# Scaling the softmax probabilities after the next unit's maxima instead of before them, in a two-layer attention kernel on eight cores

## The chip, the cores and the metric

One Trainium2 chip. All 8 of its cores run the same program, each on 2 of the 16 sequences. The metric is the device time of the slowest core in microseconds. PE is the tensor engine, DVE the vector engine, ACT the scalar engine, POOL and SP the two others, which only issue DMAs here.

## The reference, cut to what matters

```python
# x: (16, 2048, 1024) fp32; 16 heads of 64; causal
x = x + attn(layernorm(x))      # qkv, rope, softmax(q k^T / 8) v, w_out
x = x + ffn(layernorm(x))       # a 1024x1024 product, its weight built from small factors
# inside attn, for every sequence and head:
scores = einsum('bhtd,bhsd->bhts', q, k) / sqrt(64)
scores = where(causal, scores, -inf)
out    = einsum('bhts,bhsd->bhtd', softmax(scores), v)
```

## The kernel before, in words

After a short setup each core goes through its 2 sequences one after the other. For each it normalises and projects (phase 1), does the attention (phase 2), and then the output projection and the second layer (phase 3). The change is in phase 2.

Phase 2 is cut into units. A unit is one block of 128 queries (tt, from 0 to 15) of one head (hh, 16 of them): 256 units a sequence, in order of tt, and within a tt in order of the head. A unit sees 128(tt+1) keys. These are cut into spans of at most 512 keys: one span for tt 0 to 3, two for 4 to 7, three for 8 to 11, four for 12 to 15. The last 128 columns of the last span hold the causal diagonal and are handled apart. The parts of a unit are so its full spans, what lies ahead of the diagonal in the last span, and the diagonal: 1 to 5 parts.

Each engine has one queue, which it works off in order. The loop at the end of the stage builds all queues. In its step g it adds work of four different units:

1. `stage_b_dve(g-1)`, DVE. First the small chain of unit g-1, four instructions on a few columns: L785, L790, L794, L798. They turn the sums that ACT has left into one factor for each part. Then the scaling: one L815 for each part multiplies the bf16 probabilities (`pt`) by the factor. The chain waits for the last small ACT instruction of unit g-1 (L768).
2. `stage_a(g)`. PE: two score matmuls for each span (L652) into PSUM banks 0 to 3. DVE: one maximum for each full span (L679), the masking of the diagonal (L687), the maximum of the part ahead of it (L695) and of the diagonal (L701), then L708, L713 and L717, which bring the parts' maxima together. ACT: one exponential for each part with its own maximum (L731, L746, L757), and L768, which waits for L717.
3. `stage_c(g-2)`, PE: the products of V with the transposed probabilities of unit g-2 (L878), tt+1 of them. They wait for ACT's copies.
4. `stage_b(g-1)`. PE: tt+1 transposes of 128x128 of the scaled probabilities (L844), span after span into the two PSUM banks 6 and 7 in turn. The transposes of a span wait for L815 of that span, and for the ACT copy that empties the bank. ACT: one copy of each span from PSUM to SBUF (L856).
5. `stage_d(g-3)`, DVE: the result of unit g-3 is taken out of PSUM (L893 for even heads, L902 for odd ones).

So PE's order is: scores(g), V products(g-2), transposes(g-1), scores(g+1), and so on. ACT's order is exponentials(g), L768(g), copies(g-1). Every buffer of phase 2 is there twice, for even and for odd units.

Of the kernel before, what the change touches and what calls it, by code (L numbers as in the profile page):

```python
# [123 lines left out]
def build_nc(NB, T, stop=None, dbg=False):  # L124
# [38 lines left out]
    def sb(stack, name, shape, dt=F32, side="left"):  # L163
        return stack.enter_context(nc.sbuf_tensor(name, shape, dt, side=side))

    with es:
# [150 lines left out]
        def emit_batch(b, out_total):  # L317
# [55 lines left out]
            for tt in range(_tt_lim):  # L373
                par = tt % 2
# [3 lines left out]
                if tt < 2:  # L378
# [7 lines left out]
                      lambda e, par=par, ln=ln: e.activation(  # L386
                          out=sq_junk.ap(), in_=xt_in[par].ap(), func=AF.Square,
                          accum_out=ln.ap()[:, 1:2]),
# [4 lines left out]
                      lambda e, par=par, ln=ln: e.reduce_sum(  # L393
                          ln.ap()[:, 0:1], xt_in[par].ap(), AX.X),
# [19 lines left out]
                      lambda e, par=par, ln=ln: e.activation(  # L414
                          out=xh1[par].ap(), in_=xt_in[par].ap(),
                          func=AF.Identity,
                          bias=ln.ap()[:, 9:10], scale=ln.ap()[:, 7:8]),
# [4 lines left out]
                for half in range(2):  # L422
                    bank = pb[6 + half].ap().bitcast(BF16)
                    for j in range(4):
                        dc = 4 * half + j
                        w = []
                        if j == 0:
                            w = [("s_xhat", nxh),
                                 ("s_xT", xT_base + 2 * tt + half - 1)]
                            if tt == 0:  # L430
# [4 lines left out]
                              lambda e, par=par, dc=dc, bank=bank, j=j:  # L435
# [6 lines left out]
                          lambda e, tt=tt, half=half, bank=bank, xhatT=xhatT:  # L442
# [150 lines left out]
            if stop == "p1b":  # L593
# [11 lines left out]
            mxl = [sb(p23_es, f"mxl{b}_{p}", [128, 32], F32, side="right")  # L605
                   for p in range(2)]
# [16 lines left out]
            units = [(tt, hh) for tt in range(TT) for hh in range(16)]  # L623
            NU = len(units)
            rec = [dict() for _ in range(NU)]
# [149 lines left out]
            def stage_b_dve(i):  # L775
                tt, hh = units[i]
                par, ns, widths = rec[i]["par"], rec[i]["ns"], rec[i]["widths"]
                nmx = rec[i]["nmx"]
                doff = widths[-1] - 128
                ml = mxl[par]  # L780
                wls = [("s_fct", rec[i]["fct"])]
                if i >= 2:
                    wls.append(("s_psc", rec[i - 2]["psc"]))
                S.add("vector",
                      lambda e, ml=ml, nmx=nmx: e.tensor_mul(  # L785
                          ml.ap()[:, 12:12 + nmx], ml.ap()[:, 12:12 + nmx],
                          ml.ap()[:, 18:18 + nmx]),
                      wait=wls, inc="s_chv")
                S.add("vector",
                      lambda e, ml=ml, nmx=nmx: e.reduce_sum(  # L790
                          ml.ap()[:, 26:27], ml.ap()[:, 12:12 + nmx], AX.X),
                      wait=[("s_chv", S.now("s_chv"))], inc="s_chv")
                S.add("vector",
                      lambda e, ml=ml: e.reciprocal(ml.ap()[:, 27:28],  # L794
                                                    ml.ap()[:, 26:27]),
                      wait=[("s_chv", S.now("s_chv"))], inc="s_chv")
                S.add("vector",
                      lambda e, ml=ml, nmx=nmx: e.tensor_scalar(  # L798
                          ml.ap()[:, 18:18 + nmx], ml.ap()[:, 18:18 + nmx],
                          ml.ap()[:, 27:28], None, ALU.mult),  # L800
                      wait=[("s_chv", S.now("s_chv"))], inc="s_lrec")
                rec[i]["lrec"] = S.now("s_lrec")
                psc0 = S.now("s_psc")
                parts = []
                for s_ in range(ns - 1):
                    parts.append((SPW * s_, widths[s_]))
                dbase = SPW * (ns - 1)
                if doff > 0:
                    parts.append((dbase, doff))
                parts.append((dbase + doff, 128))  # L810
                for mi, (po, pw) in enumerate(parts):
                    wt = [("s_lrec", rec[i]["lrec"])] if mi == 0 else []
                    S.add("vector",
                          lambda e, ml=ml, mi=mi, po=po, pw=pw, par=par:
                          e.tensor_scalar(  # L815
                              ptil[par].ap()[:, po:po + pw],
                              ptil[par].ap()[:, po:po + pw],
                              ml.ap()[:, 18 + mi:19 + mi], None, ALU.mult),
                          wait=wt, inc="s_psc")
                rec[i]["psc"] = S.now("s_psc")  # L820
                rec[i]["psc_span"] = [psc0 + s_ + 1 for s_ in range(ns - 1)] \
                    + [psc0 + len(parts)]

            def stage_b(i):
                par, ns, widths = rec[i]["par"], rec[i]["ns"], rec[i]["widths"]
                psc_span = rec[i]["psc_span"]
                ev0 = S.now("s_ptev")
                rec[i]["ev0"] = ev0
                for s_ in range(ns):
                    w_ = widths[s_]  # L830
                    k_ = p2st["stg_ctr"]
                    stg = k_ % 2
                    p2st["stg_ctr"] += 1
                    bank = pb[6 + stg].ap().bitcast(BF16)
                    for j in range(w_ // 128):
                        wt = []
                        if j == 0:
                            wt = [("s_psc", psc_span[s_]),
                                  ("s_ptev", k_ - 1)]
                            if i == 0:  # L840
                                wt.append(("s_xT", nxt_done))
                        S.add("tensor",
                              lambda e, bank=bank, j=j, s_=s_, par=par:
                              e.transpose(  # L844
                                  bank[0:128, 128 * j:128 * j + 128],
                                  ptil[par].ap()[:, SPW * s_ + 128 * j:
                                                 SPW * s_ + 128 * j + 128],
                                  ident.ap()),
                              wait=wt,
                              inc="s_ptT" if j == w_ // 128 - 1 else None)  # L850
                    wt = [("s_ptT", S.now("s_ptT"))]
                    if s_ == 0 and i >= 2:
                        wt.append(("s_pvm", rec[i - 2]["pvm"]))
                    S.add("scalar",
                          lambda e, bank=bank, s_=s_, w_=w_, par=par:
                          e.activation(  # L856
                              out=ptT[par].ap()[:, SPW * s_:SPW * s_ + w_],
                              in_=bank[0:128, 0:w_], func=AF.Copy),
                          wait=wt, inc="s_ptev")
                rec[i]["ptT"] = S.now("s_ptT")  # L860
# [55 lines left out]
            for g in range(NU + 3):  # L916
                if 1 <= g < NU + 1:
                    stage_b_dve(g - 1)
                if g < NU:
                    stage_a(g)  # L920
                if 2 <= g < NU + 2:
                    stage_c(g - 2)
                if 1 <= g < NU + 1:
                    stage_b(g - 1)
                if 3 <= g:
                    stage_d(g - 3)
# [24 lines left out]
            for tt in range(TT):  # L951
                par = tt % 2
# [33 lines left out]
                for fsp in range(2):  # L986
# [9 lines left out]
                      lambda e, par=par, ln=ln: e.activation(  # L996
                          out=sq_junk.ap(), in_=x2b[par].ap(), func=AF.Square,
                          accum_out=ln.ap()[:, 1:2]),
# [3 lines left out]
                      lambda e, par=par, ln=ln: e.reduce_sum(  # L1002
                          ln.ap()[:, 0:1], x2b[par].ap(), AX.X),
# [18 lines left out]
                      lambda e, par=par, ln=ln: e.activation(  # L1022
                          out=xh2[par].ap(), in_=x2b[par].ap(),
                          func=AF.Identity,
                          bias=ln.ap()[:, 9:10], scale=ln.ap()[:, 7:8]),
# [4 lines left out]
                for half2 in range(2):  # L1030
                    bank = pb[2 + half2].ap().bitcast(BF16)
                    for j in range(4):
                        dc = 4 * half2 + j
                        wtr = []
                        if j == 0:
# [3 lines left out]
                              lambda e, par=par, dc=dc, bank=bank, j=j:  # L1039
# [5 lines left out]
                          lambda e, par=par, half2=half2, bank=bank:  # L1045
# [54 lines left out]
        if stop != "setup":  # L1100
            for b in range(NB):
                out_total = emit_batch(b, out_total)
# [74 lines left out]
```

How the kernel before makes its waits and increments, by code:

```python
                def body(e):  # L112
                    for fn, wait, itok in eng_ops:
                        for s, v in wait:
                            e.wait_ge(s, v)
                        instr = fn(e)
                        if itok is not None:
                            instr.then_inc(itok[0], itok[1])
# [5 lines left out]
def build_nc(NB, T, stop=None, dbg=False):  # L124
# [972 lines left out]
                "scb": [[], [], [], []], "oddb": [0, 0]}  # L1097
        out_total = 0
        if stop != "setup":
            for b in range(NB):
                out_total = emit_batch(b, out_total)
        f0, f1 = S.now("s_out0"), S.now("s_out1")
        fd = S.now("s_dbg")
        S.q["gpsimd"].append(
            (lambda e: (e.wait_ge(S.sem("s_out0"), f0),
                        e.wait_ge(S.sem("s_dbg"), fd) if fd else None,
                        e.wait_ge(S.sem("s_out1"), f1))[-1], [], None))
```

## Time and profile before

| | |
|---|---|
| time, median of 3 runs | 4442.52 us (4440.67 to 4453.07) |
| time of the profiled execution | 4441.69 us |
| its span, slowest core | 4440.1 us (8 cores: 4426.0 to 4440.1) |
| busy share of the span | PE 65%, DVE 61%, ACT 42%, POOL 3% |
| instructions | 68,548 |
| mean granted PE clock | 0.637 of full speed |

The span runs from the first to the last instruction. Busy shares are means over all phases. Phase 2 takes two stretches of it, from 665 to 1986 us and from 2795 to 4120 us. In a line of the timeline the first number is the start in us from the span's start, the second how long it took; several instructions of one line that follow each other are one row with their count. PEclk is the granted clock: 1.00 is 2.4 GHz and 0.50 is 1.2 GHz.

### The profile page before, as it was taken

How to read it: one execution, taken by the hardware profiler on the slowest of the kernel's cores; microseconds unless marked ns; L12 is line 12 of the kernel's file. 1: busy time of each engine (PE TensorE's matmuls, PEld its weight loads, DVE VectorE, ACT ScalarE, POOL GpSimd, SP SyncE). 2: the span in 40 equal slices, each digit the busy share in tenths (PEclk: the TensorE clock that was granted, in tenths of full speed). 3: DMA queues.
4: the chain of work that ended last, by engine and by line, in shares of the span. 5: the costliest groups of instructions: out<-in, count | busy, mean ns of one | idle time of the engine just before them, and what ended most of it. 6: DMA issues, size and time to landing. Idle time of an engine off the chain costs nothing.

```text
span 4440.1 us, 68548 instructions; the slowest of 8 cores (4426.0 to 4440.1 us)
## 1 busy us (share of the span) xinstructions
PE 2902.8 (65%) x15058; PEld 1483.8 (33%) x15058; DVE 2708.0 (61%) x9667; ACT 1868.6 (42%) x5448; POOL 149.6 (3%) x292
## 2 busy tenths in 40 slices
PE   3325553567889999886642556246778898888665
PEld 1012241133444555442211224013344445554222
DVE  4355536777777777762224653577777777777322
ACT  0130003455667777761113000244566777777211
POOL 0000000000000000000000000000000000000000
PEclk9997775555555555667775778555555555556777
DMA  0121110000000000001122111000000000000111
GB/s 3 57 71 38 35 65 3 3 3 3 3 3 3 3 3 3 3 12 53 57 81 81 31 36 43 31 3 3 3 3 3 3 3 3 3 3 3 53 57 43
DMA packets 76956, 101.15 MB, mean 23 GB/s; under 512 B 7780, under 2 KB 61172, under 8 KB 75543
## 3 DMA queue, kind: packets, MB, share of 16 engines
q1 hardware_dynamic: 63768, 75.78, 5.6%
q0 software_dynamic: 12800, 20.99, 1.4%
q8 instruction: 147, 2.41, 0.2%
q14 instruction: 241, 1.97, 0.1%
HBM read 75.77 MB, written 16.78 MB: 21 GB/s over the span
## 4 chain that ended last, share of the span: by engine, by line
DVE 32%; PE 31%; issue 15%; ACT 14%; DMA 4%; DVEq 2%; ACTq 0%; SPq 0%; POOL 0%; POOLq 0%
PE pb L652 10%; PE pb L1065 4%; DVE mxl L679 4%; PE pb L844 4%; DVE pt L815 3%; PE pb L570 3%; PE pb L971 3%; ACT pt L731 3%; ACT mxl L768 2%; ACT ptT L856 2%; ACT pt L746 2%; DMA wbf<-wqkvT 2%; PE pb L878 2%; PE pb L510 2%; DVEq L115 2%
## 5 line engine op out<-in xcount | busy, mean ns | idle before, releaser
L844 PE MATMUL pb<-identS,pt 128*128 128x128 bf16 x4352 | 580.5, 295 | 413.6 <-DVE pt L815 219.9
L731 ACT ACTIVATE pt<-pb,mxl 128x512 bf16<-128x512 f32 x768 | 526.0, 686 | 579.2 <-DVE mxl L679 559.8
L878 PE MATMUL pb<-ptT,V 128*64 128x128 bf16 x4352 | 543.1, 304 | 265.9 <-ACT ptT L856 265.7
L652 PE MATMUL pb<-KO,QO 32*128 32x512 bf16 (+3 forms) x1280 | 683.6, 542 | 0.0
L652 PE MATMUL pb<-KE,QE 32*128 32x512 bf16 (+3 forms) x1280 | 678.7, 531 | 0.0
L856 ACT ACTIVATE ptT<-pb 128x512 bf16<-128x512 bf16 (+3 forms) x1280 | 619.2, 525 | 79.7 <-PE pb L844 69.0
L878 PEld LDWEIGHTS pb<-ptT,V 128*64 128x64 bf16 x4352 | 430.9, 162 | 532.3 <-issue 531.8
L844 PEld LDWEIGHTS pb<-identS,pt 128*128 128x128 bf16 x4352 | 382.0, 128 | 589.2 <-issue 570.3
L679 DVE TENSOR_REDUCE mxl<-pb 128x1 f32<-128x512 f32 x768 | 520.5, 688 | 63.8 <-PE pb L652 50.0
L757 ACT ACTIVATE pt<-scd,mxl 128x128 bf16<-128x128 f32 x512 | 201.7, 394 | 795.3 <-DVE mxl L701 795.3
L815 DVE TENSOR_SCALAR pt<-pt,mxl 128x512 bf16<-128x512 bf16 (+3 forms) x1664 | 407.6, 303 | 56.7 <-DVE mxl L798 2.1
L510 PE MATMUL pb<-xhatT,wbb 128*128 128x512 bf16 x1024 | 264.4, 420 | 215.4 <-DVE wbb L485 92.8
L746 ACT ACTIVATE pt<-pb,mxl 128x128 bf16<-128x128 f32 (+2 forms) x384 | 180.4, 470 | 201.9 <-DVE mxl L695 184.5
L104 POOL DMA_DIRECT2D On<-ost x256 | 132.4, 517 | 3676.7 <-DVE ost L902 3661.8
L652 PEld LDWEIGHTS pb<-KE,QE 32*128 32x128 bf16 x1280 | 156.4, 122 | 290.0 <-issue 262.6
L510 PEld LDWEIGHTS pb<-xhatT,wbb 128*128 128x128 bf16 x1024 | 105.2, 106 | 374.1 <-issue 285.3
L996 ACT ACTIVATE sqjS<-x2b 128x1024 bf16<-128x1024 f32 x32 | 33.8, 1057 | 466.3 <-DVE x2b L988 466.3
L652 PEld LDWEIGHTS pb<-KO,QO 32*128 32x128 bf16 x1280 | 162.5, 127 | 200.0 <-issue 188.6
L785 DVE TENSOR_TENSOR mxl<-mxl 128x4 f32<-128x4 f32 (+4 forms) x512 | 83.2, 162 | 157.6 <-ACT mxl L768 157.6
L436 PE MATMUL pb<-identS,xh 128*128 128x128 bf16 x256 | 32.5, 305 | 223.2 <-ACT xh L414 223.2
L1081 DVE TENSOR_TENSOR x3b<-x2b,pb 128x512 f32<-128x512 f32 x64 | 41.1, 684 | 220.7 <-PE pb L1072 220.7
L570 PE MATMUL pb<-wbb,xhatT 128*128 128x256 bf16 x1024 | 134.8, 299 | 61.9 <-DVE wbb L485 61.5
(94 smaller groups left out, 3239.4 us busy)
## 6 DMA issues: line engine op xcount, KB each, us to landing
xtinS<-x SPq DMA_DIRECT2D x64, 512.0 KB, 3.8
wbf<-wqkvT SPq DMA_DIRECT2D x48, 512.0 KB, 4.0
y<-x3b POOLq DMA_DIRECT2D x32, 512.0 KB, 2.9
woF<-woutT SPq DMA_DIRECT2D x8, 1024.0 KB, 5.0
On<-ost POOLq DMA_DIRECT2D x256, 16.0 KB, 1.7
t_th_sin_hi<-th_sin_hi SPq DMA_DIRECT2D x2, 1024.0 KB, 7.1
t_th_sin_lo<-th_sin_lo SPq DMA_DIRECT2D x2, 1024.0 KB, 10.3
t_th_cos_hi<-th_cos_hi SPq DMA_DIRECT2D x2, 1024.0 KB, 14.0
```

The costliest lines, as they stand in the source:

```text
L510: wpar=wpar: e.matmul(pb[2 * ppar + eo][0:128, 0:SPW], wbuf_b[wpar].ap()[:, 256 * dck + 128 * eo: 256 * dck + 128 * eo + 128], xhatT.ap()[ ...
L570: wpar=wpar: e.matmul(pb[4 + vpar][0:128, col:col + 256], xhatT.ap()[:, T * dck + 128 * tt: T * dck + 128 * tt + 128], wbuf_b[wpar].ap()[: ...
L652: tt=tt, Qb=Qb, Kb=Kb, eo=eo: e.matmul(pb[bk][0:128, 0:w_], Qb.ap()[32 * hm:32 * hm + 32, T * jb + 128 * tt: T * jb + 128 * tt + 128], Kb. ...
L679: w_=widths[s_]: e.reduce_max(ml.ap()[:, mi:mi + 1], pb[bk][0:128, 0:w_], AX.X, negate=True),
L731: par=par, mi=mi: e.activation(out=ptil[par].ap()[:, SPW * s_: SPW * s_ + w_], in_=pb[bk][0:128, 0:w_], func=AF.Exp, bias=ml.ap()[:, mi:mi ...
L746: mi=mi, dbase=dbase: e.activation(out=ptil[par].ap()[:, dbase:dbase + doff], in_=pb[lb][0:128, 0:doff], func=AF.Exp, bias=ml.ap()[:, mi:m ...
L757: dbase=dbase, doff=doff: e.activation(out=ptil[par].ap()[:, dbase + doff: dbase + doff + 128], in_=sc_.ap(), func=AF.Exp, bias=ml.ap()[:, ...
L815: e.tensor_scalar(ptil[par].ap()[:, po:po + pw], ptil[par].ap()[:, po:po + pw], ml.ap()[:, 18 + mi:19 + mi], None, ALU.mult),
L844: e.transpose(bank[0:128, 128 * j:128 * j + 128], ptil[par].ap()[:, SPW * s_ + 128 * j: SPW * s_ + 128 * j + 128], ident.ap()),
L856: e.activation(out=ptT[par].ap()[:, SPW * s_:SPW * s_ + w_], in_=bank[0:128, 0:w_], func=AF.Copy),
L878: e.matmul(pb[pvb][0:64, 0:128], Vsb.ap()[:, 1024 * c + 64 * hh: 1024 * c + 64 * hh + 64], ptT[par].ap()[:, 128 * c:128 * c + 128], start= ...
L1065: wcol=wcol: e.matmul(pb[4 + half][0:128, 0:512], xh2T[par].ap()[:, 128 * ic:128 * ic + 128], wmat.ap()[:, wcol:wcol + 512], start=(ic == ...
```

## The change

The function that holds the small chain and the scaling is cut in two. The chain stays where it was. The scaling gets a function of its own, which the loop calls after `stage_a(g)` and `stage_c(g-2)` and ahead of the transposes. Nothing else is changed: no instruction is added or removed, and only DVE's queue has another order. In step g it was chain(g-1), scaling(g-1), maxima(g), L893/L902(g-3); it is now chain(g-1), maxima(g), scaling(g-1), L893/L902(g-3).

```diff
                 rec[i]["lrec"] = S.now("s_lrec")
+
+            def stage_b_scales(i):
+                tt, hh = units[i]
+                par, ns, widths = rec[i]["par"], rec[i]["ns"], rec[i]["widths"]
+                doff = widths[-1] - 128
+                ml = mxl[par]
                 psc0 = S.now("s_psc")
                 parts = []
                 for s_ in range(ns - 1):
...
                 if 2 <= g < NU + 2:
                     stage_c(g - 2)
                 if 1 <= g < NU + 1:
+                    stage_b_scales(g - 1)
                     stage_b(g - 1)
                 if 3 <= g:
                     stage_d(g - 3)
```

## Rows read from the trace of the kernel before

**Rows 1.** Windows with L717 alone (one for each unit); length, busy, PEclk.

```profile
664.90:897.00 232.10, 9.84 (x64) 0.50 0.01 3
897.00:1185.60 288.60, 9.84 (x64) 0.50 0.01 3
1185.60:1547.70 362.10, 9.85 (x64) 0.50 0.01 3
1547.70:1763.30 215.60, 4.92 (x32) 0.53 0.01 3
1763.30:1986.10 222.80, 4.92 (x32) 0.66 0.01 3
2795.10:4120.00 1324.90, 39.36 (x256) 0.53 0.01 3
```

**Rows 2.** Timeline of one step of tt 3: start, duration, engine, line, what.

```profile
870.42 0.16 DVE L785 TENSOR_TENSOR mxl<-mxl 128x2 f32<-128x2 f32 x1 [0.33 <-ACT mxl L768]
...
871.56 0.48 DVE L815 TENSOR_SCALAR pt<-pt,mxl 128x384 bf16<-128x384 bf16 x2
871.96 0.28 DVE L687 SCALAR_TENSOR_TENSOR scd<-pb,negmaskS 128x128 f32<-128x128 f32 x1
...
872.29 0.59 PE L844 MATMUL pb<-identS,pt 128*128 128x128 bf16 x4 [0.68 <-DVE pt L815]
...
873.54 0.15 DVE L717 TENSOR_SCALAR mxl<-mxl 128x1 f32<-128x1 f32 x1
...
874.26 0.16 DVE L785 TENSOR_TENSOR mxl<-mxl 128x2 f32<-128x2 f32 x1 [0.26 <-ACT mxl L768]
```

**Rows 3.** Timeline of one step of tt 7.

```profile
1149.86 1.13 PE L844 MATMUL pb<-identS,pt 128*128 128x128 bf16 x8 [0.15 <-DVE pt L815]
1149.91 0.68 DVE L679 TENSOR_REDUCE mxl<-pb 128x1 f32<-128x512 f32 x1
...
1150.51 0.28 DVE L687 SCALAR_TENSOR_TENSOR scd<-pb,negmaskS 128x128 f32<-128x128 f32 x1
...
1150.92 0.60 PE L652 MATMUL pb<-KE,QE 32*128 32x512 bf16 x1
...
1152.10 0.15 DVE L717 TENSOR_SCALAR mxl<-mxl 128x1 f32<-128x1 f32 x1
...
1153.95 0.75 DVE L815 TENSOR_SCALAR pt<-pt,mxl 128x512 bf16<-128x512 bf16 x3
...
1154.56 1.07 PE L844 MATMUL pb<-identS,pt 128*128 128x128 bf16 x8
```

**Rows 4.** Timeline of one step of tt 11.

```profile
1500.12 0.60 PE L652 MATMUL pb<-KE,QE 32*128 32x512 bf16 x1
...
1501.26 0.69 DVE L679 TENSOR_REDUCE mxl<-pb 128x1 f32<-128x512 f32 x1
...
1502.97 0.29 DVE L687 SCALAR_TENSOR_TENSOR scd<-pb,negmaskS 128x128 f32<-128x128 f32 x1 [0.16 <-PE pb L652]
...
1504.21 1.03 PE L844 MATMUL pb<-identS,pt 128*128 128x128 bf16 x8
...
1504.56 0.15 DVE L717 TENSOR_SCALAR mxl<-mxl 128x1 f32<-128x1 f32 x1
...
1505.02 1.06 ACT L856 ACTIVATE ptT<-pb 128x512 bf16<-128x512 bf16 x2
...
1505.74 0.59 PE L844 MATMUL pb<-identS,pt 128*128 128x128 bf16 x4 [0.49 <-ACT ptT L856]
...
1506.42 0.60 ACT L856 ACTIVATE ptT<-pb 128x512 bf16<-128x512 bf16 x1 [0.34 <-PE pb L844]
```

**Rows 5.** Timeline of one step of tt 15, at half clock.

```profile
1922.28 0.15 DVE L717 TENSOR_SCALAR mxl<-mxl 128x1 f32<-128x1 f32 x1
...
1922.35 1.03 PE L844 MATMUL pb<-identS,pt 128*128 128x128 bf16 x8
...
1930.15 0.15 DVE L717 TENSOR_SCALAR mxl<-mxl 128x1 f32<-128x1 f32 x1
```

## The prediction

> **What bounds the kernel now.** I read the page first. No engine is near full in the mean, so the shares say little, and the time must be read from the stages. The windows come next. L717 stands once in every unit, so the length of a window over its count is the length of a step [rows 1]. The reader is to see that phase 2 of the first sequence (the first five windows) takes 1321 us and that of the second 1325 us, 2646 of the span's 4440 us together, and that a step grows from 3.6 us (tt 0 to 3) over 4.5, 5.7 and 6.7 to 7.0 us. The granted clock is 0.50, the lower of its two levels, up to tt 11, and 0.53 and 0.66 behind that. The phases around are not touched.
>
> Then the timeline, one step in each regime, for which wait comes last. I measure from the start of L717, the end of a unit's maxima.
>
> *tt 3* [rows 2]. DVE closes the ring by itself, with one hop to ACT: L717 to L785 0.72 us (L768 lies between), L785 to L815 1.14, L815 to L687 0.40, L687 to L717 1.58; the sum is 3.84. PE has transposed unit g-1 and gone on to the scores of g+1 while DVE still takes the maxima of g.
>
> *tt 7* [rows 3]. The same ring with one L679 in front: a step of 4.70 (from 1149.86 to 1154.56). The transposes of g-1 start at the same time as the first maximum of g, and the scores of g+1 start 1.06 later, well ahead of L717 (1152.10). They are ready a step before they are wanted. This lead is what I look at below.
>
> *tt 11* [rows 4]. The ring now goes through PE and ACT. From the first score matmul to the first maximum 1.14 us; two more spans, paced by PE, 1.71, so 0.855 each; L687 to L717 1.59; L717 to the first copy 0.46; the copy frees a bank and the third span's transposes start 0.72 later; by tt 3's and tt 7's rate of 0.13 for a transpose (1.06 for 8) four take 0.53, and the next scores start. The sum is 6.15, as the timeline has it (scores at 1500.12, and 0.53 behind 1505.74). The window over tt 8 to 11 has a mean of 5.66, since in its lower tt the last span is shorter. Here the scaling (in the 1.14 us in which DVE has no scores anyway) costs nothing at all.
>
> *tt 15* [rows 5]. PE is all but full: the transposes start 0.07 behind L717, because the V products end only then. The step is 7.87 at half clock.
>
> **What the change does, step by step.** No instruction comes or goes. On DVE the scaling of g-1 moves behind the maxima of g. What it takes off: for tt 0 to 7 the ring of DVE loses L815, 0.40 for two of them in tt 3 [rows 2], and the wait for the end of L798 that only L815 has, which I put at 0.11. For tt 8 and up it takes off nothing, as said. What it puts on: the transposes of g-1 can start only behind L717(g) and the first L815. On PE they stand ahead of the scores of g+1, and the maxima of g+1 need those. So the lead of the scores is gone: DVE finishes maxima, scales, PE transposes, PE makes scores, DVE may start again.
>
> The prices. L815 follows L717 as L893 does now, some 0.14 behind it (my estimate, from gaps of 0.10 to 0.18 in the timeline; 0.15, the length of L717, is between them). From the start of a first 512-wide L815 to the transposes 0.57 (0.61 in tt 7 [rows 3], where the last V product still ends). So transposes start at 0.71 for two spans and more. With one span they wait for all of L815: 0.14 + 0.48 + 0.25 (L815's end 872.04 to 872.29 [rows 2]) = 0.87 in tt 3. Then 0.13 for each transpose, 1.14 from scores to maximum [rows 4].
>
> *tt 3*: 0.87 + 0.52 + 1.14 = 2.53 to L687, + 1.58 = 4.11, against 3.84: +0.27. *tt 7*: 0.71 + 1.06 + 1.14 = 2.91 to L679; the second span's scores come 0.855 behind, 3.77; + 1.59 (1150.51 to 1152.10 [rows 3]) = 5.36, against 4.70: +0.66. *tt 4 to 6*: the second span is short, so L687 follows L679 after DVE's own 0.60 (0.64 in tt 6), and there are fewer transposes; L687 to L717 I put at 1.32, 1.41 and 1.50, 1.59 less 0.09 for every 128 columns that L695 has fewer. Sums 4.42, 4.64, 4.91 against 4.19, 4.36, 4.53 (4.70 less 0.17 a step; the mean of the four is 4.45, the window's 4.51): +0.23, +0.28, +0.38. *tt 2*: one transpose and a quarter of the scores less than tt 3: transposes at 0.83, three of them 0.40, scores 0.93, then 1.49, together 3.65 against 3.67: -0.02. *tt 0 and 1*: PE's way to L687 is 1.4 and 1.8 us, DVE's own 1.75 (0.72 + 1.14 - 0.11), so DVE stays the ring or nearly, and gains what it sheds: -0.28 each (0.11, and 0.17 for a short L815, my estimate beside tt 3's 0.20 apiece). The sum over tt 0 to 7 is +1.22 us; times 16 heads and 2 sequences, **+39 us**.
>
> *tt 8 to 11*: transposes at 0.71, the first copy 0.68 behind them (1505.74 to 1506.42 [rows 4]) at 1.39, instead of 0.46. All that follows is as before: +0.93. Times 4 x 32: **+119 us**.
>
> *tt 12 to 15*: in tt 15 transposes start at 0.71 instead of 0.07 [rows 5]: +0.64. Between 0.93 (tt 11) and 0.64 on a line: 0.86, 0.79, 0.71, 0.64, together 3.0, times 32: **+96 us**.
>
> *The clock*. With 6.15 us in tt 11 and 7.87 in tt 15 a step at half clock would be 6.58, 7.01, 7.44 and 7.87 on a line: 6.79 in the mean of tt 12 and 13, 7.66 in that of 14 and 15. The windows have 6.74 and 6.96 [rows 1], since full clock is granted at times, and that is when PE is fullest. The change puts a pause of about 0.7 us on PE in every unit, just there. If that takes all stretches of full clock away, it costs (0.05 + 0.70) x 32 = 24 a sequence: **+48 us**. If none, 0. The row nearest to the new state is tt 11's, with pauses and 0.50, so I take 48.
>
> By the Trainium skill ("TensorE: Matmul & The Clock Gate", the part on the HAM clock gate) the half clock is the default and sustained activity releases it; the trace agrees, 0.50 in the sparse stages and 0.66 in the fullest [rows 1]. By it too the sum has the 48. The same page (step by step of a matmul) says that matmuls stay in program order and only weight loads are pulled ahead. By that the scores of g+1 can't pass waiting transposes; the trace agrees, the scores of tt 11 stay behind transposes that waited 0.49 for a copy [rows 4].
>
> **Sum**: 39 + 119 + 96 + 48 = 302 us. The profiled execution took 4441.7 and the median is 4442.5, within 1 us of each other, so nothing is to be corrected: 4744 us, 6.8% slower.
>
> **Bounds of the unknown prices.** L717 to L815 0.10 to 0.18 for 450 units: -18 and +18. L815 to transposes 0.50 (0.25, a third of the 0.75 of three [rows 3], and 0.25) to 0.61: -31 and +18. Clock: 0 to 48. The copies: were a second wait for L815 to show in the second bank's transposes (0.25 for each unit from tt 8 on), +64. Nothing excludes a gain but the order of PE's queue. Together 4650 to 4800.
>
> **The rivals.**
>
> *The clock stays.* The pause is added, but full clock comes as often: 254 us, 4696. For it: even in tt 15 now there are pauses between copies and transposes. Against: none at tt 11.
>
> *DVE's ring decides everywhere* (the other side). Were the scores of g+1 not held up, tt 3 would be 3.84 - 0.51, and + 0.15 as L785 now waits for L815 and L893: -0.36; tt 7 likewise (0.66 and 0.11 off, 0.41 put on). About -0.31 for each unit of tt 0 to 7, 256 units: -80 us, and nothing from tt 8 on: 4363. It decides where transposes and scores together are done within DVE's own 1.75 us from L717 to its next maximum. I have 2.53 in tt 3 and 2.91 in tt 7, so it can only hold for tt 0 and 1.
>
> *Every handover costs more than now.* Scaling, transposes, copy, transposes, scores are a chain with no slack, and the second bank's L815 wait shows: 302 + 80, 4825.
>
> *No change.* From tt 8 on the copies would have to be late anyway, by 0.9 us of exponentials. The first copy already follows L768 at once [rows 4], so I see no such slack: 4442.
>
> **How the numbers follow.** Forecast 0.60, clock stays 0.18, dearer handovers 0.12, DVE's ring 0.06, no change 0.04. The range 4650 to 4800 takes in the first two and the bounds, and leaves out about 2 in 10. About 0.3%, 13 us, is what a measurement of this kernel can tell from no change. Faster 0.06, same 0.03, slower 0.91; of "no change" a quarter goes to slower by a little more than that.
>
> **What will show it.** Step lengths by the same windows: tt 0 and 1 shorter by 0.3, tt 2 the same, tt 7 near 5.4, tt 8 to 11 longer by 0.9, tt 15 at 8.5. L815 directly behind L717. PE's transposes (L844) waiting for L815 in all units. L679 waiting for PE (L652) in tt 4 to 7, where it now waits for nobody. Granted clock 0.50 in tt 12 to 15. I am wrong if PE starts the scores of g+1 before L717(g), or if ACT's first copy in tt 11 still comes 0.5 behind L717; and in size if the clock of tt 14 and 15 stays at 0.66.

## The result, and the profile after

| | before | after |
|---|---|---|
| median | 4442.53 us (8 runs, 4438.34 to 4482.90) | 4733.84 us (8 runs, 4730.92 to 4752.31) |
| ratio | | 1.0646, 95% interval 1.0617 to 1.0676 |
| span of the slowest core | 4440.1 us | 4733.0 us |
| mean granted PE clock there | 0.637 | 0.611 |

The change costs 291 us, 6.5%. The forecast was 4744 us (4650 to 4800). In the kernel after, the scaling is L821, the transposes are L850, the copies L862, the V products L884, and L893/L902 are L899/L908; the lines up to L798 have kept their numbers.

The windows over L717 again, cut at the same units as [rows 1] (length, busy and count of L717, PEclk):

```profile
666.00:890.20 224.20, 9.84 (x64) 0.50 0.01 3
890.20:1196.00 305.80, 9.83 (x64) 0.50 0.01 3
1196.00:1622.50 426.50, 9.85 (x64) 0.50 0.01 2
1622.50:1870.50 248.00, 4.92 (x32) 0.50 0.01 2
1870.50:2135.70 265.20, 4.92 (x32) 0.50 0.01 2
2943.60:4412.90 1469.30, 39.35 (x256) 0.50 0.01 3
```

Against [rows 1]: tt 0 to 3 are 8 us shorter, tt 4 to 7 17 longer, tt 8 to 11 64 longer, tt 12 and 13 32, tt 14 and 15 42; the second sequence is 144 longer. 148 and 144 are the whole difference of the two spans, 293 us. And the clock of 0.53 and 0.66 in the last two windows is 0.50 now.

Where the engines wait shows in the costliest groups of the page (busy, mean of one | idle before, and for whom):

```profile
L850 PE MATMUL pb<-identS,pt 128*128 128x128 bf16 x4352 | 594.7, 302 | 852.0 <-DVE pt L821 730.8
L679 DVE TENSOR_REDUCE mxl<-pb 128x1 f32<-128x512 f32 x768 | 530.8, 692 | 569.9 <-PE pb L652 569.8
L862 ACT ACTIVATE ptT<-pb 128x512 bf16<-128x512 bf16 (+3 forms) x1280 | 627.1, 531 | 522.2 <-PE pb L850 516.9
```

The same three groups in the kernel before:

```profile
L844 PE MATMUL pb<-identS,pt 128*128 128x128 bf16 x4352 | 580.5, 295 | 413.6 <-DVE pt L815 219.9
L679 DVE TENSOR_REDUCE mxl<-pb 128x1 f32<-128x512 f32 x768 | 520.5, 688 | 63.8 <-PE pb L652 50.0
L856 ACT ACTIVATE ptT<-pb 128x512 bf16<-128x512 bf16 (+3 forms) x1280 | 619.2, 525 | 79.7 <-PE pb L844 69.0
```

The reader is to see a closed chain: the transposes wait for the scaling (731 us in all, 220 before), the maxima wait for the scores (570 us, 50 before), the copies for the transposes (517 us, 69 before). These are sums of idle time over the whole kernel; how much of it lies on the path that sets the time is read from the steps below.

A step of tt 7, to be held against [rows 3]:

```profile
1148.16 0.15 DVE L717 TENSOR_SCALAR mxl<-mxl 128x1 f32<-128x1 f32 x1
1148.27 0.75 DVE L821 TENSOR_SCALAR pt<-pt,mxl 128x512 bf16<-128x512 bf16 x3
...
1148.87 1.01 PE L850 MATMUL pb<-identS,pt 128*128 128x128 bf16 x8 [1.43 <-DVE pt L821]
...
1149.82 0.60 PE L652 MATMUL pb<-KE,QE 32*128 32x512 bf16 x1
...
1150.96 0.69 DVE L679 TENSOR_REDUCE mxl<-pb 128x1 f32<-128x512 f32 x1 [0.82 <-PE pb L652]
...
1151.81 0.29 DVE L687 SCALAR_TENSOR_TENSOR scd<-pb,negmaskS 128x128 f32<-128x128 f32 x1 [0.16 <-PE pb L652]
...
1153.40 0.15 DVE L717 TENSOR_SCALAR mxl<-mxl 128x1 f32<-128x1 f32 x1
```

Measured from L717: scaling at 0.11, transposes at 0.71, scores at 1.66, first maximum at 2.80, mask at 3.65, next L717 at 5.24. DVE has done its chain by then and stands for 0.82 us. In [rows 3] the scores had started before L717.

A step of tt 11, to be held against [rows 4]:

```profile
1557.87 0.15 DVE L717 TENSOR_SCALAR mxl<-mxl 128x1 f32<-128x1 f32 x1
...
1558.59 1.01 PE L850 MATMUL pb<-identS,pt 128*128 128x128 bf16 x8 [1.00 <-DVE pt L821]
...
1559.33 1.09 ACT L862 ACTIVATE ptT<-pb 128x512 bf16<-128x512 bf16 x2 [0.91 <-PE pb L850]
...
1560.07 0.59 PE L850 MATMUL pb<-identS,pt 128*128 128x128 bf16 x4 [0.47 <-ACT ptT L862]
...
1560.59 0.60 PE L652 MATMUL pb<-KE,QE 32*128 32x512 bf16 x1
...
1561.73 0.69 DVE L679 TENSOR_REDUCE mxl<-pb 128x1 f32<-128x512 f32 x1 [1.60 <-PE pb L652]
```

Transposes 0.72 behind L717, first copy at 1.46 (0.46 before), third span's transposes at 2.20, scores at 2.72. And tt 15, where PE was all but full [rows 5]:

```profile
2059.18 0.15 DVE L717 TENSOR_SCALAR mxl<-mxl 128x1 f32<-128x1 f32 x1
...
2059.89 1.01 PE L850 MATMUL pb<-identS,pt 128*128 128x128 bf16 x8 [0.57 <-DVE pt L821]
...
2061.37 1.07 PE L850 MATMUL pb<-identS,pt 128*128 128x128 bf16 x8 [0.47 <-ACT ptT L862]
```

PE now pauses twice in a step: 0.57 us ahead of the first transposes and 0.47 us for the copy. The step of [rows 5] has the second pause alone:

```profile
1923.85 1.07 PE L844 MATMUL pb<-identS,pt 128*128 128x128 bf16 x8 [0.47 <-ACT ptT L856]
```

### The profile page after: what moved, and what is told of

Read it like the earlier page. It is cut to its first block, busy times and chain, and to the rows that moved or that the text cites. A ratio compares the mean times of both kernels' runs of the same rounds, so it can differ in the third digit from the quotient of the medians.

```text
span 4733.0 us, 68548 instructions; the slowest of 8 cores (4719.3 to 4733.0 us)
## 1 busy us (share of the span) xinstructions
PE 3002.4 (63%) x15058; PEld 1528.3 (32%) x15058; DVE 2663.7 (56%) x9667; ACT 1936.4 (41%) x5448; POOL 149.7 (3%) x292
## 4 chain that ended last, share of the span: by engine, by line
PE 43%; DVE 30%; issue 15%; ACT 6%; DMA 4%; DVEq 2%; ACTq 0%; SPq 0%; POOL 0%; POOLq 0%
PE pb L652 18%; PE pb L850 10%; DVE pt L821 4%; PE pb L1072 4%; ACT ptT L862 3%; DVE scd L687 3%; DVE mxl L701 3%; PE pb L570 3%; PE pb L978 3%; DVE mxl L679 2%; PE pb L510 2%; DMA wbf<-wqkvT 2%; DVE mxl L708 2%; DVE mxl L713 2%; DVEq L115 2%
## 5 line engine op out<-in xcount | busy, mean ns | idle before, releaser
L850 PE MATMUL pb<-identS,pt 128*128 128x128 bf16 x4352 | 594.7, 302 | 852.0 <-DVE pt L821 730.8
L679 DVE TENSOR_REDUCE mxl<-pb 128x1 f32<-128x512 f32 x768 | 530.8, 692 | 569.9 <-PE pb L652 569.8
L862 ACT ACTIVATE ptT<-pb 128x512 bf16<-128x512 bf16 (+3 forms) x1280 | 627.1, 531 | 522.2 <-PE pb L850 516.9
L850 PEld LDWEIGHTS pb<-identS,pt 128*128 128x128 bf16 x4352 | 396.6, 130 | 1042.3 <-issue 1021.0
L652 PE MATMUL pb<-KO,QO 32*128 32x512 bf16 (+3 forms) x1280 | 713.2, 565 | 0.0
L652 PE MATMUL pb<-KE,QE 32*128 32x512 bf16 (+3 forms) x1280 | 708.8, 554 | 0.0
L884 PE MATMUL pb<-ptT,V 128*64 128x128 bf16 x4352 | 566.0, 313 | 24.0 <-ACT ptT L862 17.9
L884 PEld LDWEIGHTS pb<-ptT,V 128*64 128x64 bf16 x4352 | 448.1, 168 | 293.5 <-issue 293.3
L821 DVE TENSOR_SCALAR pt<-pt,mxl 128x512 bf16<-128x512 bf16 (+3 forms) x1664 | 407.6, 303 | 2.5 <-issue 2.1
L687 DVE SCALAR_TENSOR_TENSOR scd<-pb,negmaskS 128x128 f32<-128x128 f32 x512 | 147.0, 287 | 50.6 <-PE pb L652 48.6
L768 ACT ACTIVATE mxl<-mxl 128x4 f32<-128x4 f32 (+4 forms) x512 | 151.2, 295 | 43.2 <-DVE mxl L717 40.3
```

What stands on the lines that cost most here:

```text
L652: tt=tt, Qb=Qb, Kb=Kb, eo=eo: e.matmul(pb[bk][0:128, 0:w_], Qb.ap()[32 * hm:32 * hm + 32, T * jb + 128 * tt: T * jb + 128 * tt + 128], Kb. ...
L679: w_=widths[s_]: e.reduce_max(ml.ap()[:, mi:mi + 1], pb[bk][0:128, 0:w_], AX.X, negate=True),
L687: e.scalar_tensor_tensor(sc_.ap(), pb[lb][0:128, doff:doff + 128], 1.0, negmask.ap(), ALU.mult, ALU.add),
L821: e.tensor_scalar(ptil[par].ap()[:, po:po + pw], ptil[par].ap()[:, po:po + pw], ml.ap()[:, 18 + mi:19 + mi], None, ALU.mult),
L850: e.transpose(bank[0:128, 128 * j:128 * j + 128], ptil[par].ap()[:, SPW * s_ + 128 * j: SPW * s_ + 128 * j + 128], ident.ap()),
L862: e.activation(out=ptT[par].ap()[:, SPW * s_:SPW * s_ + w_], in_=bank[0:128, 0:w_], func=AF.Copy),
```

## The experiments

Steps are medians of the distances from one L717 to the next (L724 where lines have moved) among the 16 units of a tt, in the first sequence. In tt 14 and 15 a kernel can have steps at either clock, and a median then shows the one or the other, so the last row has the mean of tt 15:

| us | before | after | e4 | e1 | e2 | e5 | e10 | e12 | e11 |
|---|---|---|---|---|---|---|---|---|---|
| tt 0 | 3.31 | 2.98 | 3.31 | 2.98 | 3.31 | 2.98 | 2.98 | 3.31 | 2.98 |
| tt 3 | 3.84 | 4.09 | 3.83 | 3.28 | 3.84 | 3.28 | 4.09 | 3.84 | 3.28 |
| tt 7 | 4.70 | 5.25 | 4.83 | 4.39 | 4.70 | 4.12 | 5.24 | 4.70 | 4.12 |
| tt 8 | 5.29 | 6.31 | 5.89 | 4.83 | 5.07 | 4.72 | 5.68 | 5.07 | 4.49 |
| tt 11 | 6.13 | 7.15 | 6.73 | 6.12 | 6.12 | 6.29 | 6.53 | 5.59 | 5.12 |
| tt 13 | 7.02 | 7.76 | 7.34 | 7.02 | 7.02 | 7.69 | 7.07 | 6.25 | 6.25 |
| tt 15 | 7.07 | 8.49 | 8.08 | 7.69 | 6.88 | 8.54 | 7.70 | 6.53 | 6.53 |
| tt 15, mean | 7.13 | 8.51 | 7.77 | 7.13 | 7.08 | 8.55 | 7.18 | 6.74 | 6.55 |

Each experiment was measured beside runs of the kernel before of its own set, and ratios are to these. Their medians lie between 4441.5 and 4444.9 us, so a difference of a few us between kernels of different sets means nothing.

### e1: the scores ahead of the transposes

`stage_a` is cut in two, `stage_s` (PE's scores) and the rest, and the scores of g+1 are queued ahead of the transposes of g-1.

```diff
+            stage_s(0)
             for g in range(NU + 3):
...
                 if 2 <= g < NU + 2:
                     stage_c(g - 2)
+                if g + 1 < NU:
+                    stage_s(g + 1)
                 if 1 <= g < NU + 1:
                     stage_b_scales(g - 1)
                     stage_b(g - 1)
```

> The changed kernel with one more move: on PE the scores of unit g+1 stand ahead of the transposes of unit g-1 (behind the V products of g-2). My theory is that the change lost 291 us because the late scaling makes the transposes late and the next scores are queued behind them. Then this gives all of it back and what DVE sheds on top: tt 0 to 7 fall below the kernel before by about 0.34 us a unit (-87 us), and from tt 8 on DVE's ring (5.3 us in tt 11 against 6.13) or PE's own work (5.6) sets the step, -90 us for tt 8 to 11 and some -30 us behind: 4240 us, 4200 to 4320. Rival 1, the late copies cost whatever PE's order is: tt 8 and up stay as long as in the changed kernel, about 4600 us. Rival 2, every handover is dearer: hardly better than 4734 us.

Measured: 4295.83 us beside 4444.38, ratio 0.9667 (0.9654 to 0.968). A step of tt 7 (L724 is L717, L828 the scaling, L857 the transposes, L653 the scores, L686 the first maximum):

```profile
1088.97 0.60 PE L653 MATMUL pb<-KE,QE 32*128 32x512 bf16 x1
...
1089.10 0.15 DVE L724 TENSOR_SCALAR mxl<-mxl 128x1 f32<-128x1 f32 x1
1089.21 0.75 DVE L828 TENSOR_SCALAR pt<-pt,mxl 128x512 bf16<-128x512 bf16 x3
...
1090.79 1.03 PE L857 MATMUL pb<-identS,pt 128*128 128x128 bf16 x8
...
1091.18 0.69 DVE L686 TENSOR_REDUCE mxl<-pb 128x1 f32<-128x512 f32 x1
```

The scaling is as late as in the changed kernel and the transposes are later still, 1.69 us behind L724 instead of 0.71, and yet the step is 4.39 and not 5.25: the first maximum waits for nobody. So neither late scaling nor late transposes bring the loss by themselves in these stages; what costs is that the scores stand behind them. The time is in the expected range, but from tt 10 on I had asked for too much: the step of tt 11 is 6.12, not 5.3.

### e2: the same on the kernel before

The move of e1, with the scaling where it was.

> The kernel before (scaling ahead of the maxima) with the scores of g+1 ahead of the transposes of g-1 on PE. It is the fourth corner beside before, changed and e1. My theory: tt 0 to 7 are set by DVE's ring and don't move (4.70 us in tt 7); from tt 8 on the scores come earlier and DVE's ring of about 5.6 us in tt 11 (0.72 + 1.14 + 0.85 + 1.29 + 1.59) takes over from 6.13, so -60 to -80 us there and up to -30 behind: 4350 us, 4320 to 4400. The difference of e1 to this one is then what the late scaling is worth when the scores are not held up: about -110 us. If PE's order were of no weight this would be 4443 us.

Measured: 4432.39 us beside 4444.38, ratio 0.9979 (0.9969 to 0.999). Outside the range of 4320 to 4400, and only 12 us below the kernel before. tt 0 to 7 don't move, as expected, and tt 8 falls from 5.29 to 5.07, but tt 11 stays at 6.12, as in e1. There PE is the bound in both, and not DVE: it stands still for 0.47 to 0.49 us of the step, all of it in the middle of its transposes for a copy (see e10). The kernel before has the same pause in its tt 11, 0.49 [rows 4], so there PE alone would hold its step near 6.1 too, and the ring over L717 that the prediction adds up is no longer than that. The late scaling is now worth a gain of 137 us (4432.4 - 4295.8), where with PE's own order it costs 291.

### e3: the change for tt 0 and 1 alone

```diff
                     stage_b_dve(g - 1)
+                    if units[g - 1][0] > 1:
+                        stage_b_scales(g - 1)
...
-                    stage_b_scales(g - 1)
+                    if units[g - 1][0] <= 1:
+                        stage_b_scales(g - 1)
                     stage_b(g - 1)
```

> The change for units of tt 0 and 1 alone; all others scale ahead of the maxima as before. My theory, by the step lengths of the two traces (3.31 to 2.98 us and 3.50 to 3.12): -0.35 us for each of 64 units, so 4443 - 23 = 4420 us. Rival, the shorter steps are paid back at the borders between stages or by a later start of the next ones: 4443 us.

Measured: 4420.49 us beside 4444.38, ratio 0.9946 (0.9934 to 0.9959). The steps of tt 0 and 1 are 2.99 and 3.13, and nothing is paid back at the border.

### e4: PE's part of the change alone

```diff
                         if j == 0:
                             wt = [("s_psc", psc_span[s_]),
                                   ("s_ptev", k_ - 1)]
+                            if s_ == 0 and i + 1 < NU:
+                                wt.append(("s_mx", rec[i + 1]["mxM"]))
```

> The kernel before, DVE's order untouched, but the transposes of unit g-1 also wait for L717 of unit g. It puts PE's part of the change in alone. My theory: transposes start about 0.4 us behind L717 instead of 0.71, so tt 0 to 6 hardly move (tt 3: 0.4 + 0.52 + 1.14 + 1.58 = 3.64, under DVE's 3.84), tt 7 gets 5.05 us, tt 8 to 11 +0.6 to +0.7 us each, tt 12 to 15 +0.35 to +0.6, and the full clock of tt 12 to 15 is mostly lost: 4590 to 4640 us. Rival, the loss comes from DVE's new order itself (late scaling, crowded DVE): 4443 us.

Measured: 4606.65 us beside 4444.38, ratio 1.0365 (1.035 to 1.0381). In tt 11 (L846 is the transposes):

```profile
1499.79 0.15 DVE L717 TENSOR_SCALAR mxl<-mxl 128x1 f32<-128x1 f32 x1
1500.09 1.01 PE L846 MATMUL pb<-identS,pt 128*128 128x128 bf16 x8 [0.59 <-DVE mxl L717]
```

With DVE's queue untouched, transposes 0.30 us behind L717 give a step of 6.73, transposes 0.72 behind it (the change) one of 7.15: 0.42 later, 0.42 longer. In tt 8, 13 and 15 the two kernels are 0.42, 0.42 and 0.41 apart as well. tt 0 to 6 keep their steps and tt 7 is 0.13 longer, less than the 0.35 expected. From tt 8 on what sets the time is when the transposes start; no part of the loss is left there for DVE's new order itself. In tt 0 to 7 that order has a part, since it takes the scaling out of DVE's ring.

### e5 and e6: the V products between the transposes

e5 is e1, with the V products of g-2 behind the second span's transposes of g-1; e6 is the same with early scaling.

```diff
                           wait=wt, inc="s_ptev")
+                    if s_ == min(1, ns - 1):
+                        mid()          # stage_c(g - 2), no longer ahead of the scores
```

> e1 with one more move on PE: the V products of g-2 stand between the second and the third span's transposes of g-1, so that PE has other work while ACT empties the two banks, and the V products no longer stand directly behind transposes whose copies they need. In e1's tt 11 PE paused 0.47 us for a copy, and ACT sat idle 1.64 us before its copies. My theory: PE's pauses are what holds e1 at 6.1 us there, and DVE's ring is 5.3 (6.2 in tt 15). tt 0 to 7 as in e1, tt 9 to 11 5.1, 5.3 and 5.6 us (-40 us in all), tt 12 to 15 0.4 to 0.6 below e1 (-60 us): 4190 us, 4150 to 4250. Rival: PE's own work at half clock, or the copies that ACT makes only behind the exponentials, hold the step at 6.1 whatever the order: 4296 us.

> e5 with the scaling ahead of the maxima, as in the kernel before. It shows what the late scaling is worth once PE no longer holds anything up. My theory: tt 0 to 7 stay as before (DVE's ring with L815 in it), tt 8 and up fall to DVE's ring with the scaling, 5.6 us in tt 11: 4360 us, 4330 to 4410, so that late scaling is worth 150 to 180 us there. Rival, PE has no part in it: 4432 us as in e2.

Measured: e5 4410.41 us beside 4441.53, ratio 0.9933 (0.9917 to 0.995); e6 4564.49, ratio 1.0278 (1.0262 to 1.0293). Both missed: they are slower than the expected ranges, and slower than the rivals too (4296 and 4432). Up to tt 8 e5 is faster than e1 (4.12 against 4.39 in tt 7, where e1's V products wait 0.57 us for their copies), but from tt 12 on it is much slower. In tt 15:

```profile
1893.38 0.69 ACT L738 ACTIVATE pt<-pb,mxl 128x512 bf16<-128x512 f32 x1
...
1894.31 0.58 PE L653 MATMUL pb<-KE,QE 32*128 32x512 bf16 x1 [1.57 <-ACT pt L738]
```

Four spans fill all four score banks. The scores of g+1 must wait until ACT's exponentials of g have emptied the first one, and ACT makes these only behind the copies. In e1 the V products filled this wait; here PE stands for some 1.57 us in each unit of tt 15. The late scaling is again worth a gain, 4564 - 4410 = 154 us.

### e7: a filler in the pause

Four transposes of the identity are put ahead of the first span's transposes in tt 12 to 15. They compute nothing that is used.

```diff
                     bank = pb[6 + stg].ap().bitcast(BF16)
+                    if s_ == 0 and len(widths) == 4:
+                        for jf in range(4):
+                            S.add("tensor",
+                                  lambda e, bank=bank, jf=jf: e.transpose(
+                                      bank[0:128, 128 * jf:128 * jf + 128],
+                                      ident.ap(), ident.ap()),
+                                  wait=[("s_ptev", k_ - 1)] if jf == 0
+                                  else ())
```

> The changed kernel with four more transposes of the identity for each unit of tt 12 to 15, into the bank that the first span's transposes then overwrite, in the pause that PE has behind the V products (0.57 us in tt 15; four take 0.43 at half clock). They compute nothing that is used. Theory: the pause took the stretches of full clock away, so filling it brings a good part of them back (granted clock in tt 14 and 15 above 0.50, steps of 8.0 instead of 8.1 and 8.5): 4700 us, 4680 to 4720. Rival, the clock falls for another reason than this pause, and the clock stays at 0.50 with the same steps: 4734 us, or a few us more.

Measured: 4709.99 us beside 4441.53, ratio 1.0607 (1.0591 to 1.0623), 24 us less than the changed kernel, with more work on PE. The windows of tt 12 and 13 and of tt 14 and 15:

```profile
1620.60:1865.50 244.90, 4.91 (x32) 0.52 0.01 2
1865.50:2125.40 259.90, 4.91 (x32) 0.55 0.01 2
```

The granted clock is above 0.50 again, though not at the 0.53 and 0.66 of [rows 1]. These two windows are 8.4 us shorter than in the changed kernel and those of the second sequence 9.1, so 17.5 of the 24 us lie there. The median step of tt 15 is 8.49 as before: the gain comes from the few steps at full clock. So this pause has a part in the loss of the clock, and filling it, but not the pause for the copy, gave back about a third of what the clock costs here (some 50 us, see tt 12 to 15 below). It is not enough by itself, as e10 shows.

### e8: each order where it is better

e5's order for tt 0 to 8, e1's from tt 9 on.

```diff
+                between = tg <= 8 and g <= NU     # tg: the tt of unit g-1
+                if not between and 2 <= g < NU + 2:
+                    stage_c(g - 2)
```

> e5's order on PE (V products between the transposes) for units of tt 0 to 8, e1's (V products ahead of the next scores) from tt 9 on. e5 was faster than e1 up to tt 8 (4.12 against 4.39 us in tt 7, 4.70 against 4.83 in tt 8) and slower from tt 12 on, where the scores of the next unit need the banks that this unit's exponentials empty, and the V products had filled that wait. Theory: the stages are independent, so the better halves add up, 4296 - (0.24 + 0.13) x 32 = 4284 us, 4278 to 4290. Rival, an order in one stage changes the start or the clock of the next: 4296 us or more.

Measured: 4281.34 us beside 4444.88, ratio 0.9638 (0.9624 to 0.9653). The stages add up, to 3 us.

### e9 and e10: two spans in one bank, one copy for both

```diff
-                    k_ = p2st["stg_ctr"]
-                    stg = k_ % 2
-                    p2st["stg_ctr"] += 1
+                    if s_ % 2 == 0:
+                        k_ = p2st["stg_ctr"]
+                        stg = k_ % 2
+                        p2st["stg_ctr"] += 1
+                    off = 512 * (s_ % 2)
+                    last = s_ % 2 == 1 or s_ == ns - 1
```

Transposes of a second span go to columns from 512 on, ACT copies up to 1024 columns behind the last of them, and the V products wait once for 8 tiles. e9 is e8 with it, e10 the changed kernel with it.

> e8, with the transposes of two spans in one PSUM bank (1024 bf16 columns) and one ACT copy for both. Transposes then never wait for a copy of their own unit: in e1's tt 11 and 15 PE paused 0.47 and 0.67 us for it. Theory: PE sets the step from tt 9 on, and each pause is worth its length: 0.3 to 0.5 us a unit in tt 9 to 15, so 4284 - 90 = 4195 us, 4170 to 4240. Rival: ACT's copy starts later, since it needs 8 transposes instead of 4 (0.5 us later), and holds the exponentials or the V products by as much: 4284 us.

> The changed kernel with nothing but the pairs of e9 (two spans in one bank, one copy). My reading of its tt 8 to 15 is: transposes 0.71 us behind L717, first copy 0.68 later, the third span's transposes another 0.72 later, then the next scores. Without the wait for the copy the next scores start 0.71 + 0.133 for each transpose behind L717, so 1.91 us in tt 8 instead of 2.31, and about 0.4 us less in every unit of tt 8 to 15: -100 us, and some full clock back: 4625 us, 4600 to 4650. What is left against the kernel before is then the late start of the transposes alone. Rival, the hop over ACT is not in the ring of the changed kernel: 4734 us.

Measured: e9 4369.39 us beside 4444.88, ratio 0.9835 (0.982 to 0.985), 88 us slower than e8; e10 4529.64, ratio 1.0195 (1.0178 to 1.0212), 204 us faster than the changed kernel. In e10's tt 11 (L855 transposes, L872 copies):

```profile
1524.58 0.15 DVE L717 TENSOR_SCALAR mxl<-mxl 128x1 f32<-128x1 f32 x1
...
1525.29 1.44 PE L855 MATMUL pb<-identS,pt 128*128 128x128 bf16 x12 [1.00 <-DVE pt L821]
...
1526.45 1.51 ACT L872 ACTIVATE ptT<-pb 128x1024 bf16<-128x1024 bf16 x2 [1.33 <-PE pb L855]
...
1526.66 0.60 PE L652 MATMUL pb<-KE,QE 32*128 32x512 bf16 x1
```

The transposes start 0.71 behind L717 as in the changed kernel, but the scores follow at 2.08 instead of 2.72. The step is 0.62 shorter, where I had 0.4, and the time is below the range of 4600 to 4650. So the hop over ACT was in the ring. e9 shows the other side of the same edit (L903 is the V products):

```profile
1435.32 1.51 ACT L879 ACTIVATE ptT<-pb 128x1024 bf16<-128x1024 bf16 x2 [2.54 <-PE pb L862]
...
1436.59 0.82 PE L903 MATMUL pb<-ptT,V 128*64 128x128 bf16 x6 [1.00 <-ACT ptT L879]
```

Here the V products of a unit stand directly behind its own transposes and need the copy at once. It starts later and is longer, and PE stands for 1.00 us. The rival of that run had this mechanism right, but at 4284 us it expected no more than a lost gain; the edit costs 88 us.

e10 and e5 also tell about the clock. Their windows of tt 14 and 15:

```profile
1808.40:2034.50 226.10, 4.92 (x32) 0.62 0.01 3
1703.40:1970.00 266.60, 4.92 (x32) 0.61 0.01 2
```

In tt 15 at half clock PE pauses 0.57 and 0.47 us in each step of the changed kernel, which has 0.50. With the second pause alone (the kernel before) the two windows have 0.66, with the first alone (e10, 0.57 to 0.58 us) 0.62, and with the first filled (e7) 0.55. e5 has one pause of some 1.57 us, longer than both together, and still 0.61. So the clock is not lost to the pause of 0.57 us as such, nor to the idle time of a step; the two pauses together go with 0.50, and which property of PE's work the clock answers to stays open.

### e11 and e12: what the others point to

e12 is the kernel before with the pairs alone. e11 has pairs everywhere; up to tt 11 late scaling with PE's order scores(g+1), transposes(g-1), V products(g-2), and from tt 12 on the order of the kernel before.

```diff
+                    if not late(g - 1):          # late: tt <= 11
+                        stage_b_scales(g - 1)
...
+                if g + 1 < NU and late(g + 1):
+                    stage_s(g + 1)
                 if 1 <= g < NU + 1:
+                    if late(g - 1):
+                        stage_b_scales(g - 1)
                     stage_b(g - 1)
+                if v_last and g >= 2:            # v_last: unit g is late
+                    stage_c(g - 2)
```

> Late scaling, scores of g+1 first and V products of g-2 last on PE for tt 0 to 11; from tt 12 on the order of the kernel before (early scaling, scores not ahead). Pairs of spans in one bank with one copy everywhere. e9 showed what pairs cost where the V products stand directly behind the transposes of the unit ahead and need their copies (tt 9: 5.88 against 5.25 us); here the V products behind the transposes are of g-2, whose copies are long made. Theory: with no pause left PE's own work at half clock sets tt 9 to 11: 5.0, 5.3 and 5.6 us (e8: 5.23, 5.69, 6.12); tt 12 to 15 fall to 6.3 to 6.7 (e8: 6.5 to 7.0), so 4281 - 78 = 4203 us, 4170 to 4270. Rival, ACT's order (copies of g-1 ahead of the exponentials of g+1, which empty the banks for the scores of g+2) is the ring with three spans and keeps tt 9 to 11 at e8's steps: 4255 us.

> The kernel before with nothing but the pairs. It is the corner to e10: what the kernel before owes to the wait for a copy in the middle of its transposes. Theory by the rings: tt 8 5.07, tt 9 5.3, tt 10 5.5, tt 11 5.7, and 6.3 to 6.7 in tt 12 to 15, together 2.6 us less for each head: 4444 - 85 = 4360 us, 4330 to 4400. The change on top of pairs (e10, 4530 us) then costs 170 us instead of 291: the rest of its loss is the hop over ACT. Rival, the first copy is later by 0.5 us and holds the V products as much as the pause did: 4444 us.

Measured: e11 4150.26 us beside 4442.54, ratio 0.9343 (0.9325 to 0.9362); e12 4343.32, ratio 0.9775 (0.9758 to 0.9791). e11 was faster than its range (4170 to 4270), in two ways that the steps show. I had put PE's own work too high: in tt 8 to 10 the granted clock is still 0.50, and yet tt 9 and 10 have 4.65 and 4.98 us where I had 5.0 and 5.3. And in tt 11, where PE no longer pauses at half clock, the granted clock is 0.66 instead of 0.50; that the pauses are the reason was not tested apart. Its windows, cut at the same units as [rows 1]:

```profile
667.60:870.50 202.90, 9.83 (x64) 0.50 0.02 4
870.50:1121.20 250.70, 9.84 (x64) 0.50 0.02 3
1121.20:1435.70 314.50, 9.85 (x64) 0.54 0.01 3
1435.70:1632.70 197.00, 4.92 (x32) 0.60 0.01 3
1632.70:1840.60 207.90, 4.91 (x32) 0.60 0.01 3
```

e11 is the fastest kernel of this study, 6.6% under the kernel before and 12% under the changed one.

With these runs the change has been made on four kernels that differ in the order of PE's queue, or in how ACT's copies are cut:

| PE's part | early scaling | late scaling | the change |
|---|---|---|---|
| as it was | 4443 | 4734 | +291 |
| pairs (e12, e10) | 4343 | 4530 | +186 |
| scores first (e2, e1) | 4432 | 4296 | -137 |
| scores first, V between (e6, e5) | 4564 | 4410 | -154 |

## Why the prediction was right, point by point

*Where the loss comes from.* Shown: the scores lost their lead because they are queued behind transposes that wait for the scaling. e4 makes only the transposes late and loses 162 us; e1 makes the scores independent of them and turns the loss into a gain of 149 us against the kernel before. The rival that DVE's ring would decide everywhere holds only for tt 0 and 1 (and once PE's order is changed, for tt 0 to 6 in e1 and for tt 7 too in e5).

*The start of the transposes.* Forecast 0.71 us behind L717; measured 0.71 in tt 7, 0.72 in tt 11, 0.71 in tt 15. The scaling follows L717 after 0.11, not 0.14, and the way on to the transposes is 0.60 instead of 0.57; that the sum is exact is luck.

*tt 0 to 7.* Forecast +39 us (its eight differences add up to 1.24 and not 1.22, which makes 40), measured (224.2 - 232.1) + (305.8 - 288.6) = 9.3 us in the first sequence, so some +19. Signs and places are right: tt 0 3.31 to 2.98, tt 3 3.84 to 4.09 (4.11 forecast), tt 7 4.70 to 5.25 (5.36). The largest mis-sized term is the time of transposes: I had 1.06 us from the first of 8 to the scores, a duration from [rows 3], and it was 0.95 (1148.87 to 1149.82), with 0.74 for 6 and 0.84 for 7. That is 0.24 of the 0.62 us by which the eight steps together are below the forecast. tt 0 and 1 gained 0.33 and 0.38, not 0.28 each (0.15), and L687 to L717 took 1.32 and 1.46 in tt 5 and 6, not 1.41 and 1.50 (0.13); the rest is spread.

*tt 8 to 11.* Forecast +119 us, measured 2 x 64.4 = 129. The first copy comes 1.00 later, not 0.93, since it starts 0.74 behind the first transpose and not 0.68. e10 shows that the hop over ACT is part of the ring.

*tt 12 to 15.* Forecast 96 for the late start and 48 for the clock, together 144; measured 2 x (32.4 + 42.4) = 150, or 147 with the second sequence's own windows (512.5 us against 440.2). The traces divide it. The steps of the kernel before that ran at 0.50 throughout have medians of 6.63, 7.02, 7.44 and 7.87 us in tt 12 to 15 (in tt 15 they are only six, over both sequences), and those of the changed kernel 7.65, 7.76, 8.04 and 8.49. The differences are 1.02, 0.74, 0.60 and 0.62, together 2.98; times 32 that is 95 us for the late start. Some 50 are left for the clock, which is 0.50 in all of these windows, as taken. So both terms were right, though the late start does not lie on the straight line of the prediction. The rival "the clock stays" (4696 us) falls by these rows. The reason given for the clock, one pause of about 0.7 us in each unit, is only a part: the pause measured 0.57, and e10 has it and keeps 0.62.

*The sum.* Forecast +302 us, measured +291, by errors of -20, +10 and +6 in these terms by the first sequence, and a second sequence that lost 144 instead of 148; the spans of the two traces are 293 us apart. So the total is closer than its parts: an error of 20 us is mostly covered by two of the other sign. The dearer handovers of the third rival (4825 us) did not come.

My later expectations were weaker than the prediction: six of twelve missed their ranges. For e2, e5, e6 and e9 I took a ring for the step, or a pause for its price, where PE, ACT's copies or the four score banks held it, and the kernels were slower than expected; each had one more wait in it than I had counted. e10 and e11 were faster than expected.

## What to carry to other kernels

Before moving an instruction back in its queue, look at what stands behind its consumer in the consumer's queue: here the new order was no loss for DVE itself, but the scores of the next unit sat behind the waiting transposes on PE. The same edit can be a gain or a loss by the order of another engine, so try it together with that order; here late scaling took 137 us off once the scores went first. And a chain over several engines that is short of slack is best judged by stage, since the best order of units with one or two spans was not that of units with four.

## What the runs showed that I had not expected

Two short pauses of PE in each step, 0.57 and 0.47 us of 8.49 in tt 15, went with a granted clock of 0.50 (1.2 GHz) through tt 12 to 15, while either of them alone, or one of 1.57 us, left 0.61 to 0.66 in tt 14 and 15. Four useless transposes in the first of them made the kernel 24 us faster. One ACT copy of 1024 columns and one of 512 took 1.51 us together, where two of 512 took 1.09 and a third 0.60, so fewer copies gained 0.18 us of ACT as well. Whether transposes can go to one half of a bank while ACT still reads the other half, which would make the pairs unnecessary, was not tried.
